# Attention scores and row maxima as two 64-row tiles of TensorE, with a rewritten last feed-forward, a moved K subtraction and hand-placed table loads

**Profiler page.** How to read it: one execution, slowest core, us unless ns; L and a number is a source line. 1 busy time by engine, 2 the same in 40 slices (tenths; PEclk the granted TensorE clock), 3 DMA queues, 4 the chain that set the end, 5 groups by cost and what they waited for, 6 DMA issues and landing times. The chain is left out here.

```text
span 2936.5 us, 64354 instructions
## 1 busy us (share of the span) xinstructions
PE 2567.5 (87%) x19818; PEld 1767.6 (60%) x19818; DVE 2185.2 (74%) x4452; ACT 1616.0 (55%) x3140; POOL 829.0 (28%) x980
## 2 busy tenths in 40 slices
PE   5966799999999656999999999786999999998798
PEld 3652466666666434666666666673666666665686
DVE  4449677777777776777777777675777777776898
ACT  2421466666666432666666666333666666665443
POOL 2000222222222102222222231351222222221576
PEclk9969799999999876999999999797999999999799
DMA  5600232233233001332232232112323323322000
GB/s 158 214 29 20 64 72 65 66 81 69 52 81 71 18 1 43 83 71 62 69 80 66 55 71 51 37 31 53 70 52 81 71 55 76 71 59 71 9 0 11
DMA packets 69754, 180.31 MB, mean 61 GB/s; under 512 B 14316, under 2 KB 41312, under 8 KB 69184
## 3 DMA queue, kind: packets, MB, share of 16 engines
q1 hardware_dynamic: 69668, 179.23, 24.7%
HBM read 71.34 MB, written 0.82 MB: 25 GB/s over the span
## 5 line engine op out<-in xcount | busy, mean ns | idle before, releaser
L895 DVE TENSOR_REDUCE attn_mx<-attn_pmax 100x1 f32<-100x484 f32 (+1 forms) x2304 | 1446.8, 655 | 329.4 <-PE attn_pmax L735 299.3
L1015 ACT ACTIVATE attn_pbuf<-attn_sc 128x800 f32<-128x800 f32 x1152 | 962.4, 838 | 331.3 <-PE attn_sc L760 312.7
L735 PE MATMUL attn_pmax<-attn_T,attn_R 96*100 96x484 f32 (+1 forms) x2304 | 900.0, 425 | 13.6 <-DVE attn_mx L895 6.9
L760 PE MATMUL attn_sc<-attn_R,attn_T 100*128 100x400 f32 (+1 forms) x2304 | 672.6, 374 | 0.3
L735 PEld LDWEIGHTS attn_pmax<-attn_T,attn_R 96*100 96x100 f32 x2304 | 369.9, 167 | 332.4 <-DVE attn_mx L895 282.3
L780 PE MATMUL attn_acc<-attn_pbuf,all_vaug 128*32 128x200 f32 x9288 | 517.6, 340 | 26.5 <-issue 25.0
L780 PEld LDWEIGHTS attn_acc<-attn_pbuf,all_vaug 128*32 128x32 f32 x9288 | 241.9, 109 | 256.6 <-issue 198.2
L760 PEld LDWEIGHTS attn_sc<-attn_R,attn_T 100*128 100x128 f32 (+1 forms) x2304 | 361.7, 185 | 19.7 <-issue 10.7
L1081 POOL TENSOR_TENSOR attn_R<-attn_ms,all_mask 4x400 fp32r<-4x400 f32 x192 | 163.5, 851 | 533.2 <-ACT attn_ms L1006 533.2
L1073 POOL TENSOR_TENSOR attn_hl<-attn_qb,attn_hl 32x100 fp32r<-32x100 f32 x192 | 76.0, 396 | 779.0 <-ACT attn_hl L1000 779.0
L1006 ACT ACTIVATE attn_ms<-attn_sc 4x100 f32<-4x100 f32 x192 | 47.3, 246 | 335.1 <-PE attn_sc L760 279.2
(11 more groups left out here) (285 smaller groups left out, 3208.9 us busy)
## 6 DMA issues: line engine op xcount, KB each, us to landing
attn_T<-attn_khi SPq DMA_DIRECT2D x384, 180.5 KB, 3.7
all_cT<-in_ctxT SPq DMA_DIRECT2D x64, 722.0 KB, 4.2
attn_T<-attn_klo SPq DMA_DIRECT2D x192, 180.5 KB, 3.9
bidaf_cN<-in_ctx SPq DMA_DIRECT2D x16, 704.0 KB
ffn_w<-in_L_fc1T SPq DMA_DIRECT2D x1, 2048.0 KB, 8.3
ffn_w<-in_L_fc2T SPq DMA_DIRECT2D x1, 2048.0 KB, 12.2
ffn_bias<-in_L_bias SPq DMA_DIRECT2D x1, 1024.0 KB
all_X<-in_x SPq DMA_DIRECT2D x1, 800.0 KB
```

Source lines behind the costliest of these rows:

```text
L735: nc.tensor.matmul(pmax[0:S, k % 2, 0:MC[c]], R[0:KROWS, g, h, :], T[0:KROWS, par, g, at:at + MC[c]], start=True, stop=True).then_inc(max_ ...
L760: mm = nc.tensor.matmul(sc[0:n, 2 * (j % 2) + i, 0:GQ], T[0:SROWS, par, g, t * P:t * P + n], R[0:SROWS, g, :, :].rearrange("p h s -> p (h ...
L895: dve.tensor_reduce(mx[:, sp, h, c:c + 1], pmax[0:S, k % 2, 0:MC[c]], AX.X, ALU.max)\
L1015: act.activation(pbuf[:, place(g, j), :, :], sc[:, 2 * (j % 2):2 * (j % 2) + 2, 0:GQ], ACT.Exp)\
```

**Old kernel.**

| | before |
|---|---|
| median of 3 runs | 2937.76 us (2937.09 to 2948.58) |
| profiled execution | 2938.47 us, span 2936.5 us |
| PE (TensorE matmul) busy | 2567.5 us, 87% |
| PEld (weight load) busy | 1767.6 us, 60% |
| DVE (VectorE) busy | 2185.2 us, 74% |
| ACT (ScalarE) busy | 1616.0 us, 55% |
| POOL (GpSimd) busy | 829.0 us, 28% |
| mean granted TensorE clock | 0.942 |

**Task.**

```python
# layers 1..3 (scale differs)
q = (LN(x) @ Wq.T + bq).reshape(N, Lq, 16, 8); k, v likewise from ctx (16, 1444, 128)
energy = jnp.einsum('nqhd,nkhd->nhqk', q, k) * scale
score = jax.nn.softmax(energy, axis=-1)
out = jnp.einsum('nhqk,nkhd->nqhd', score, v).reshape(N, Lq, 128)
x = x + out @ Wo.T + bo
# last feed-forward: 8 experts, all computed, the two best per row weighted
logits = LN(x) @ router_w.T
topk_vals, topk_idx = jax.lax.top_k(logits, 2); routing_w = softmax(topk_vals)
h = gelu(jnp.einsum('td,ehd->eth', flat, fc1_w) + fc1_b)          # 128 -> 512 per expert
y = jnp.einsum('eth,eoh->eto', h, fc2_w) + fc2_b                  # 512 -> 128
x = x + jnp.einsum('te,eto->to', combine, y)
```

**Modification.**

- T and R have two halves of 64 partitions, each with two heads: in each half the high part (16 rows), the low part (16), two rows of shift (ones in T, minus the maximum in R), and the high part again (16), then rows of zero weight; 50 rows are used. A row maximum product runs on one half, and the halves alternate; the two halves write different banks. A score pair has four products of 200 columns in place of two of 400: for each context tile one on each half, to different banks.
- The query weights are laid out again by GpSimd at the start of each layer, with 7 small loads per half for bias and mask. K is stacked with six transfers per group in place of three; the rows of ones take 16 transfers in place of 8. The shift rows are written by two GpSimd instructions in place of one, and so is the low part of the query. The transposed maxima are copied by ScalarE in 128 partitions in place of 4.
- VectorE subtracts K's high part two places earlier in its order, and the fourth K chunk moves from place 6 to place 5.
- ScalarE's tables are loaded by hand at the start of blocks.
- The last feed-forward has a routine of its own: all 128 chunks are unrolled, weights are split into high and low per expert during the first group, ScalarE makes the GELU and its high part, VectorE the low part, and the gate is applied once per expert to the output of the down product (a multiplication and an addition on VectorE) instead of once per chunk.

```diff
+PR = 2 * HD
+HALF_ROWS = 64
+SHIFT_ROW = 2 * PR
+PART_ROWS = (0, PR, SHIFT_ROW + 2)
+USED_ROWS = PART_ROWS[2] + PR
...
-        K_SLOTS = {NG - 1: {5: 0, 9: 1}, 0: {1: 2, 6: 3}}
+        K_SLOTS = {NG - 1: {5: 0, 9: 1}, 0: {1: 2, 5: 3}}
...
+        def half(p, at=0, n=USED_ROWS):
+            return slice(HALF_ROWS * p + at, HALF_ROWS * p + at + n)
...
-                    for i, part in enumerate((khi, klo, khi)):
-                        sp.dma_start(T[QUAD * i:QUAD * (i + 1), par, g, :].bitcast(F32), part[rows, par, :].bitcast(F32))\
-                          .then_inc(stacked[g], 16)
+                    for p in range(2):
+                        rows = slice(QUAD * g + PR * p, QUAD * g + PR * (p + 1))
+                        for at, part in zip(PART_ROWS, (khi, klo, khi)):
+                            sp.dma_start(T[half(p, at, PR), par, g, :].bitcast(F32), part[rows, par, :].bitcast(F32))\
+                              .then_inc(stacked[g], 16)
...
-                h, c = k // len(MC), k % len(MC)
+                p, x, c = k % 2, k // 2 // len(MC), k // 2 % len(MC)
                 at = sum(MC[:c])
-                nc.tensor.matmul(pmax[0:S, k % 2, 0:MC[c]], R[0:KROWS, g, h, :], T[0:KROWS, par, g, at:at + MC[c]],
+                nc.tensor.matmul(pmax[0:S, p, 0:MC[c]], R[half(p), g, x, :], T[half(p), par, g, at:at + MC[c]],
                                  start=True, stop=True).then_inc(max_psum, 1)
...
                 for i in range(2):
                     t = 2 * j + i
                     n = tile_rows(t)
-                    mm = nc.tensor.matmul(sc[0:n, 2 * (j % 2) + i, 0:GQ], T[0:SROWS, par, g, t * P:t * P + n],
-                                          R[0:SROWS, g, :, :].rearrange("p h s -> p (h s)"), start=True, stop=True)
+                    for p in range(2):
+                        mm = nc.tensor.matmul(sc[0:n, 2 * (j % 2) + p, i * 2 * S:(i + 1) * 2 * S],
+                                              T[half(p), par, g, t * P:t * P + n],
+                                              R[half(p), g, :, :].rearrange("p h s -> p (h s)"), start=True, stop=True)
                 mm.then_inc(score_psum, 1)
...
-                    if k - 2 in K_SLOTS.get(g, {}):
-                        chunk = K_SLOTS[g][k - 2]
+                    if k in K_SLOTS.get(g, {}):
+                        chunk = K_SLOTS[g][k]
...
-                act.activation(ms[KROWS:SROWS, :], p_shift[KROWS:SROWS, :], ACT.Copy).then_inc(shift_sb, 1)
+                act.activation(ms[:], p_shift, ACT.Copy).then_inc(shift_sb, 1)
...
+            act.preload_act_table(ACT.Exp)
...
-                pool.tensor_tensor(R[KROWS:SROWS, g, :, :], ms[KROWS:SROWS, :].unsqueeze(1).to_broadcast([HG, HG, S]),
-                                   m.mask[KROWS:SROWS, :].unsqueeze(2).to_broadcast([HG, HG, S]), ALU.mult)\
-                    .then_inc(shift_rows, 1)
+                for p in range(2):
+                    rows = half(p, SHIFT_ROW, 2)
+                    pool.tensor_tensor(R[rows, g, :, :], ms[rows, :].unsqueeze(1).to_broadcast([2, 2, S]),
+                                       m.mask[rows, :].unsqueeze(2).to_broadcast([2, 2, S]), ALU.mult)\
+                        .then_inc(shift_rows, 1)
...
+            def activate(N):
...
+                act.activation(s[:, N % L, :], p_up[:, N % L, 0:GT], ACT.Gelu_apprx_tanh, bias=b1[:, n:n + 1])\
+                   .then_inc(act_ready, 1)
+
+            def high(N):
...
+                act.activation(h_hi[:, N % L, :], s[:, N % L, :], ACT.Copy).then_inc(hi_ready, 1)
...
+            def low(N):
...
+                dve.tensor_tensor(h_lo[:, N % L, :], s[:, N % L, :], h_hi[:, N % L, :], ALU.subtract)\
+                   .then_inc(lo_ready, 1)
+
+            def weigh(k):
...
+                dve.tensor_tensor(part[:], p_o[:, k % 2, 0:GT], g_sb[:, k % 2, :], ALU.mult).then_inc(gated, 1)
+                dve.wait_ge(gated, k + 1)
+                dve.tensor_tensor(accs, accs, part[:], ALU.add).then_inc(summed, 1)
```

More of the change, by code:

```diff
@@ L558, in attention_phase @@
     HEADS_SLOT = 5
[L559 removed]
+    MOVED = 16 * 2 * 7
+    STACK = 16 * 3 * 2
     with ExitStack() as ctx:
@@ L652, in stack @@
                 for g in range(NG):
[L653 to L654 removed]
+                    if g >= NG - 2 and not first:
                         sp.wait_ge(stacked[g], STACK * b)
[L658 to L660 removed]
+                    for p in range(2):
[3 more added lines that the diff above has]
+                              .then_inc(stacked[g], 16)
+            sp.wait_ge(pads, 2)
+            for p in range(2):
+                for i, at in enumerate(PART_ROWS):
+                    rows = slice(QUAD * i + PR * p, QUAD * i + PR * (p + 1))
+                    sp.dma_start(bqr[half(p, at, PR), :], m.d[f"L{layer}_bq"][rows, :]).then_inc(moved, 16)
+                    sp.dma_start(m.mask[half(p, at, PR), :], m.d["mask"][rows, 2 * p:2 * p + 2]).then_inc(moved, 16)
+                rows = slice(KROWS + 2 * p, KROWS + 2 * p + 2)
+                sp.dma_start(m.mask[half(p, SHIFT_ROW, 2), :], m.d["mask"][rows, 2 * p:2 * p + 2]).then_inc(moved, 16)
             stack(0, 0, first=True)
@@ L1071, in query @@
                 pool.wait_ge(q_sb, s + 1)
[L1072 to L1076, removed]
+                for p in range(2):
+                    low = half(p, SHIFT_ROW, PR + 2)
+                    pool.tensor_tensor(hl[low, :], qb[low, :], hl[low, :], ALU.subtract).then_inc(q_own, 1)
+                pool.wait_ge(q_own, 2 * s + 2)
+                pool.tensor_tensor(R[:, g, :, :], hl[:].unsqueeze(1).to_broadcast([P, 2, S]),
+                                   m.mask[:].unsqueeze(2).to_broadcast([P, 2, S]), ALU.mult)\
                     .then_inc(q_rows, 1)
@@ L1088, in context_low @@
                     .then_inc(c_lo, 1)
+            pool.memset(bqr[:], 0.0).then_inc(pads, 1)
+            if layer == 1:
+                pool.memset(m.mask[:], 0.0).then_inc(pads, 1)
+            else:
+                pool.sem_inc(pads, 1)
+            pool.memset(WqR[:], 0.0).then_inc(wq_ready, 1)
+            pool.wait_ge(wq_ready, 1)
+            three = w["WqT"].rearrange("k g (i p r) -> k g i p r", i=3, p=2)
+            for i, at in enumerate(PART_ROWS):
+                pool.tensor_copy(WqR[:].rearrange("k g (p r) -> k g p r", p=2)[:, :, :, at:at + PR],
+                                 three[:, :, i, :, :]).then_inc(wq_ready, 1)
             for j in AV_HELD:
@@ L1788, in topk_moe_ffn @@
-        expert_ffn(nc, m, a, loaded, loads, wr, [w1], w2, HC, ACT.Gelu_apprx_tanh, b1, b2, route, val, work, gates)
+        xs = Split(a, "xs", [P, B, S], loaded=False)
+        ghl = a.sb("ghl", [S, B, P], F32R)
+        gT = a.sb("gT", [P, B, S], F32R)
+        s = a.sb("s", [P, L, GT])
+        pick_raw = s[:].rearrange("p l t -> p (l t)")[:, 0:E * P].rearrange("p (e q) -> p e q", e=E)
+        h_hi, h_lo = (a.sb(n, [P, L, GT], F32R) for n in ("h_hi", "h_lo"))
+        g_sb = a.sb("g_sb", [P, 2, GT])
@@ new lines, in topk_moe_ffn, with expert, group, _ @@
+        ln = LayerNorm(nc, m, a, p_up)
+        block = a.ctx.enter_context(nc.Block())
+        def expert(e):
+            return slice(HC * e, HC * (e + 1))
+        def group(i):
+            return slice(BG * i, BG * (i + 1))
+        @block.sync
+        def _(sp):
+            sp.dma_start(wr[:], m.d["L3_router_wT"]).then_inc(small_loaded, 16)
+            sp.dma_start(b1[:], m.d["L3_b1"]).then_inc(small_loaded, 16)
+            sp.dma_start(w1.raw, m.d["L3_fc1T"]).then_inc(w1_loaded, 16)
+            sp.dma_start(pick_raw, m.d[f"pick{E}"]).then_inc(late_loaded, 16)
+            sp.dma_start(b2[:], m.d["L3_b2"]).then_inc(late_loaded, 16)
+            sp.dma_start(w2.raw, m.d["L3_fc2T"]).then_inc(w2_loaded, 16)
@@ new lines, in _, with three, up, down @@
+        @block.tensor
+        def _(pe):
+            def three(out, w_hi, w_lo, x_hi_part, x_lo_part, start, stop):
+                nc.tensor.matmul(out, w_hi, x_hi_part, start=start, stop=False)
+                nc.tensor.matmul(out, w_lo, x_hi_part, start=False, stop=False)
+                return nc.tensor.matmul(out, w_hi, x_lo_part, start=False, stop=stop)
+            def up(N):
+                i, n = divmod(N, NCH)
+                if i == 0 and n % HC == 0:
+                    pe.wait_ge(w1_lo, n // HC + 1)
+                if n == 0:
+                    pe.wait_ge(x_lo, i + 1)
+                if N >= L:
+                    pe.wait_ge(act_ready, N - L + 1)
+                three(p_up[:, N % L, 0:GT], w1.hi[:, n, :], w1.lo[:, n, :],
+                      *(x[:, group(i), :].rearrange("p b s -> p (b s)") for x in (xs.hi, xs.lo)), True, True)\
+                    .then_inc(up_psum, 1)
+            def down(N):
+                i, n = divmod(N, NCH)
+                k = N // HC
+                if i == 0 and n % HC == 0:
+                    pe.wait_ge(w2_lo, n // HC + 1)
+                if n % HC == 0 and k >= 2:
```

(134 more changed lines are left out.)

179 lines of the change are left out of this document (135 added, 44 removed).

**Estimate beforehand.** TensorE's order of work was taken to bound steady attention. From 2938 us, attention -95, K subtraction -15, last feed-forward -27, tables -5 and layouts and transfers +14 gave 2810 us, range 2640 to 2960 us.

**Effect.** New time over old: 1.295, so slower.

The changed kernel takes 3821.19 us (median of 4, 3783.18 to 3846.62) against 2938.99 us before in the same runs: ratio 1.295, interval 1.2851 to 1.3049. The ratio is one of means over fast runs alone, which leaves out the run of 3846.62 us. The changed kernel is 882 us slower, where 2810 us was forecast. The profiled execution took 3820.87 us, its span is 3819.0 us and its mean granted TensorE clock 0.671, where it was 0.942.

The account below looks back on a forecast made before the run.

Parts of the forecast that it names:

- TensorE's order of work bounds attention, VectorE next: Steady attention: TensorE busy 47.05 of 50 us, VectorE 38.87; VectorE's 299.3 us idle is roughly the most a faster TensorE wins.
- Half of the score columns saves 1.0 us a step: Attention scores: halving twelve products a step, each estimated at 0.16 us of stream, saves 1.0 us.
- adjacent maxima on different halves 0.6 us: Attention row maxima: adjacent products on different array halves may overlap, saving 0.2 us three times a step.
- Every change of the array's form costs about as much as around the 32-column products: Attention: 64-row products meeting full-array work add about eleven tiling changes a step, charged 1.1 us net.
- 95 us of gain: Attention in all: savings less the charge for tiling changes give net -0.5 us a step, -95 us.
- The forecast's slower case: Attention: every tiling change costs its full 0.27 us, 3 us a step against 1.6 saved, half absorbed: about 3010 us; slower 0.25.
- The earlier K subtraction gives about 15 us: Before K products TensorE idles 77.1 us for the subtraction; its earlier place gives perhaps 15 us beyond the attention gain.
- the last feed-forward 27 us: Last feed-forward: ScalarE binds near 1.2 us a chunk, -17 us over 128 chunks; splitting weights by expert starts it 10 us earlier.
- tables 5 us: ScalarE's table loads become hidden, saving 5 us.
- Layouts and transfers ahead of each layer cost 14 us: Ahead of each layer: more transfers and layouts add 14 us in all.

**Why the prediction was wrong.**

The main cause: in the changed kernel the products for maxima and scores, a little over half of TensorE's busy time (1778 of 3442 us), use 50 of the array's 128 rows, and TensorE is then granted its low clock for most of attention. From 400 to 900 us the granted clock was 0.65 in place of 1.00; at the low level (0.50, 1.2 GHz) attention ran at 0.90 to 0.96 VectorE instructions each us, at the high level at 1.47 to 1.49, and before the change at 1.51 to 1.54.

What shows it:

- With attention's old full-array products back, and the rest of the change kept, the kernel took 2860.4 us at clock 1.00, against 3821 us.
- With only the use of the array taken back (114 rows in each product, the new layout, transfers and GpSimd work kept) it took 2922 us at clock 1.00. The use of the array, form and rows together, costs 900 us, and the layout and transfers at most 61 us.
- In the 2860 us kernel, cutting the rows of maxima and scores from 96 and 100 to 65, with every instruction, column and order kept, brought the clock to 0.84 and the time to 3288 us. Of the three properties tried, this is the one that lowered the clock of steady attention by itself, in one run. Halving the score columns did not (1.00, 2757 us), nor did six more products in 64-row form a step (1.00, 3230 us), nor both together (1.00, 3077 us, with a longer stretch at 0.50 at the start of a layer only); with the 65 rows added to both it was 0.67 and 4358 us.
- In the changed kernel, issuing the 50-row scores twice left the clock low (0.62, 4051 us), while issuing the 128-row products with V twice brought it to 0.97 and the kernel to 3329 us, faster by 492 us with more work.
- The changed kernel's TensorE also stands idle for 2.5 to 3.5 us between the rounds of its loop, which it did not before. These waits do not explain the low clock. Between 390 and 900 us five of the clock's falls (near 395, 532, 638, 747 and 873 us) have no such wait within 40 us. With the products with V doubled the waits stay, and behind each of them between 400 and 1000 us the clock is low for only 3 to 7 us. The kernels with 65 rows have no such waits in attention and fall all the same. But such a wait can start a low stretch: with the scores doubled the clock fell at 491 and 764 us, at two of them, and stayed low for 105 and 27 us. How much of the changed kernel's low time began so is open.

What it is about the rows is open in part. A row maximum's weights have 24 rows that are not zero both in the changed kernel and in the one with 114 rows (clock 0.65 and 1.00), so these weights alone do not decide. But those two kernels differ in form too, and the 65-row products leave out rows that held numbers, so the rows that an instruction names and the numbers that stream through them were not tried apart. The Trainium skill's page "TensorE: Matmul & The Clock Gate", under "What's actually happening", has the chip set this clock by "how busy the PE has been recently", at two levels of 1.2 and 2.4 GHz. The two levels agree with the traces, but the profile's busy share doesn't tell when: PE was busy 480.66 of 500 us in the changed kernel at 0.65, and 476.17 of 500 us before at 1.00.

```profile
400.00:900.00 500.00, 480.66 (x3287) 283.22 (x3286) 276.46 (x528) 241.79 (x458) 107.91 (x197) 0.65 0.31 51
...
400.00:900.00 500.00, 476.17 (x4108) 320.06 (x4107) 390.01 (x755) 330.75 (x650) 142.04 (x186) 1.00 0.29 67
```

(Windows of steady attention, the changed kernel and then the kernel before; the clock is the third number from the end.)

Step by step:

1. *TensorE's order of work bounds attention, VectorE next.* Right for the kernel before. VectorE's reductions cost the same after (654 ns each), and its wait for TensorE took up the loss (299.3 us to 1014.4 us).
2. *Half of the score columns saves 1.0 us a step, adjacent maxima on different halves 0.6 us.* Right in kind, and in size taken together. The overlap is there. Two adjacent maxima span 0.46 us at the high clock in place of 0.73 us, three times a step 0.8 us, more than forecast. Four score products span 0.47 us where the pair took 0.53 us or 0.61 us: 0.06 to 0.14 us each time in place of 0.16 us, so 0.4 to 0.8 us a step.
3. *Every change of the array's form costs about as much as around the 32-column products, and the 64-row form adds some eleven a step, 1.1 us net.* The mechanism is right: the weight loader stands idle 0.23 us also ahead of V, query and transposed maxima at the high clock, and 0.42 us at the low one. The Trainium skill's "TensorEngine Tiling (Array Packing)", under "Key Properties", states that changing the tiling mode drains the engine; the trace agrees. The sizes of steps 2 and 3 about cancel: at the high clock the tiled kernel keeps 1.47 to 1.49 VectorE instructions each us against 1.54 with full-array products, and VectorE is busy 73% of the time there against 80%. Over some 2000 us of attention these 3 to 9% are an estimate of 70 to 180 us lost, where 95 us of gain were forecast. So the charge of 1.1 us a step for changes was too small. The forecast's slower case does not follow from its own terms either: 3 us a step less 1.6 us, halved, is 134 us, and with the other terms that is about 3040 us and not 3010 us.
4. *The failed step: the sum was taken at the clock of before.* Each duration came from stretches at 1.00, and neither the forecast nor its slower case (3010 us, all changes of form paid in full) had a term for the clock. With 14 to 61 us for the layout (step 6) and the 70 to 180 us of step 3 on top of 2860 us, the changed kernel would take 2940 to 3100 us at the high clock by this estimate; the remaining 720 to 880 us are the clock. A range up to 2960 us could not hold that.
5. *The earlier K subtraction gives about 15 us, the last feed-forward 27 us, tables 5 us.* Right in direction, too small in sum (47 us): the rest of the change, alone, saved 78 us. The wait of 77.1 us ahead of the K products fell to 1.3 us. From its first statistics to the end the last feed-forward takes 195 us (3623.7 to 3819.0 us) where it took 233 us (2703.8 to 2936.5 us), 37 us less; a chunk takes about 1.13 us (276 products in 50 us, at 6.25 a chunk) with ScalarE busy 44.44 of 50 us, close to the 1.2 us forecast. That leaves about 41 us to the K subtraction and the tables, which were not tried apart. Not all of the 77.1 us was won, as TensorE's waits for the row-maximum reductions grew from 6.9 us to 49.3 us in that kernel.
6. *Layouts and transfers ahead of each layer cost 14 us.* About right where it can be read, and the source of the number was not given: TensorE's waits ahead of the first products with V of a layer were 39.7 us in the changed kernel and 26.1 us with all of attention taken back, 13.6 us less. With only the use of the array taken back the kernel was 61 us slower than with all of attention taken back, but these waits were 63.5 us there, with eight more transfers ahead of each layer, so 61 us is the most that the layout can cost.

**What to carry to other kernels.**

Before cutting a TensorE product into fewer rows, ask what the clock will do: a kernel that runs at 2.4 GHz with products over 96 and 100 rows can lose it when they use 50 or 65, and then everything on TensorE, also what wasn't touched, takes longer (the 16 unchanged products with V 1.56 us in place of 0.88 us). Read the granted clock by stretch before any duration, since the busy share hides it. A cheap test is to issue some products over all rows twice: here the kernel got faster by 492 us with more work, with the mean clock up from 0.65 to 0.97.

**What the hardware showed that was not expected.**

- Fewer rows did not change the duration of a product at a given clock but lowered the clock: the same program with 65 rows in place of 96 and 100 kept 1.54 VectorE instructions each us in stretches at 1.00 and fell to 0.91 in stretches at 0.50, 3288 us against 2860 us.
- Both levels can last long with the same loop running: the 65-row kernel stayed at 0.50 from 400 to 540 us and at 1.00 from 560 to 660 us, and with half the columns and the added changes as well it stayed at 1.00 until 567 us and then at 0.50 to beyond 1400 us. Four runs of the changed kernel spread over 1.7% (3783 to 3847 us) where the kernel before spread over 0.4%.
- TensorE stopped for 2.7 us ahead of the query product at 810.98 us, one of 18 waits of 2.5 to 3.5 us between the rounds of its loop (six in each layer); the kernel before has none between rounds. All its waits there were 74.2 us in 21 places against 24.8 us in 7 before, some 23 or 24 of these us ahead of the first round in each; instruction loading went from 46 packets to 217. The kernel with whole-array products and the new layout had 51 packets and 26.2 us. The changed loop has more TensorE instructions (22,133 products executed against 19,829 there), so loading of instructions in the loop is the likely reason; it was not tried by itself.

```profile
807.78 0.50 PE L760 MATMUL attn_pmax<-attn_T,attn_R 50*100 50x476 f32 x1
810.98 0.47 PE L746 MATMUL attn_sc<-all_xnT,attn_WqR 128*128 x2 [2.70 <-issue]
```
